# Routing weights that travel with the expert rows, in a fused state-space, retention and mixture-of-experts kernel on one core

## The chip, the cores and the metric

One core of a Trainium2 chip runs the whole program in one launch. The metric is the time of one execution in microseconds (us) on the device, and less is better.

## The reference

The input goes through a state-space layer, a retention layer with its own feed-forward network, and a mixture of experts, each added onto its own input. The change lies in the last of them. Each of the 3072 tokens (8 batches of 384, 256 wide) picks two of eight experts; an expert takes 960 tokens at most, and a token beyond that is dropped by that expert. A shared expert serves all tokens.

```python
scores = jax.nn.softmax(logits, axis=-1)
topk_w, topk_idx = jax.lax.top_k(scores, K)
topk_w = topk_w / (topk_w.sum(-1, keepdims=True) + 1e-20) * RSF
capacity = math.ceil(CF * N * K / E)
...
keep = (pos_tok < capacity).reshape(N, K)
topk_w = topk_w * keep.astype(topk_w.dtype)
comb = jnp.zeros((N, E), jnp.float32).at[jnp.arange(N)[:, None], topk_idx].add(topk_w)
...
eo = jnp.einsum('nei,ehi->neh', jax.nn.silu(g) * u, we_down)
y = jnp.einsum('neh,ne->nh', eo, comb)
sh = jax.nn.silu(x @ ws_gate.T) * (x @ ws_up.T) @ ws_down.T
return (y + sh).reshape(orig_shape)
```

## The kernel before

Each engine runs its own list of instructions in order, and semaphores join the lists. The parts that matter here follow one another like this.

**Router.** `router` (L1136) runs twice on VectorE, for batches 0 to 3 and then 4 to 7, each time cut into pieces between other work. `weights` makes the reciprocal of the sum of the two best scores. `place(k)` (L1182) finds the slot of each token's k-th choice in the table of expert rows, and at L1193 and L1194 its weight `wgt[k]`. Every `link` is an instruction that the next one waits for.

**Rows to the experts.** ScalarE writes the normalised rows of a batch into a staging buffer `ring` (L840, L1580). `stage_marks` (L1223) adds two marks behind the 256 numbers of a row: `home`, where its result is to go, and `who[0]`, the expert of its first choice. GpSimd sends them by indirect DMA to the table in HBM (`scatter`, L1230), six DMAs a batch. A row there is 272 numbers wide.

**Experts.** Eight experts of 960 rows, in 16 units of 480: unit 2e is the first half of expert e, unit 2e+1 the second. Step r of the loop (`units`, L1338) does these things, in this order:

- TensorE: `turn(r+1)` transposes the rows of the next unit out of `xin` (L1732), `hidden_e(r)` does 24 matmuls into `blocks`, `down_e(r-1)` writes 480 result rows into the one PSUM tile `rows` (L1704 to L1706). `down_e` waits until ScalarE has read the unit before out of that tile.
- ScalarE: `x_high_e(r+1)` (L1598) waits for `turn(r+1)`; `y_of(r-2)` (L1604) copies a unit's result rows from PSUM to `y_out` with one instruction of 120x1024 (L1609); then come two SiLUs (L1587).
- VectorE splits operands in two parts for the matmuls and multiplies gate by up.
- GpSimd, for each expert: once its rows are in `xin`, three small instructions over 120x8 marks (L1403, L1405, L1407) make the result addresses `out_row`; then, for each half, it waits for `y_of` and issues four scatters of 120 rows to `expert_out` in HBM (L1413).
- SyncE: `load_tokens(e)` (L1362) reloads `xin` (two buffers, 1 MB each) with the rows of expert e. Before e = 2 and later it waits until both units of expert e-2 are turned and GpSimd has made its `out_row`, since both read that buffer.

**End.** The eighth batch's shared expert is computed after the experts. When all scatters have landed, SyncE fetches each batch's two expert results a token with one gather (L1381). VectorE's `combine(b)` (L1480) multiplies them by the weights and adds them to `H`, with six instructions of 128x256 a batch (L1488); SyncE then stores the batch (L1384).

## Time and profile before

| what | value |
|---|---|
| median of 3 runs | 634.33 us (632.7 to 634.37) |
| the profiled execution's own time | 634.9 us |
| its span, first to last instruction | 633.2 us |
| mean granted TensorE clock | 0.899 of full |
| busy: TensorE, VectorE, ScalarE, GpSimd | 76%, 68%, 47%, 23% |
| of the chain that ended last: TensorE, VectorE, DMA, GpSimd, ScalarE | 40%, 13%, 10%, 8%, 5% |

The profiled execution lasted 1.7 us longer than its span, for what lies outside the first and the last instruction. Its own time is 0.6 us above the median. A busy share is an average over the span. The state-space part, the retention part, the 19 us laps of the expert loop and the drain at the end have different limits, so the chain of waits is to be read stretch by stretch.

### The profile page before, as it was taken

To read this page: it belongs to the slowest core of one execution; us is meant where nothing else is said; L and a number is where in the kernel's file an instruction comes from. 1 tells how busy PE (TensorE), PEld (TensorE's weight loads), DVE (VectorE), ACT (ScalarE), POOL (GpSimd) and SP (SyncE) were. 2 spreads that over 40 slices of the span, in tenths; PEclk is the share of its full clock that TensorE was granted. 3 is DMA by queue.
4 is the path that set the end of the run, shared out by engine and by line. 5 is a ranking of instruction groups with operands and counts; after the bars stand their busy time and mean duration, and the time that the engine had idled before them with its cause. 6 is when DMAs were issued, how large, how long until landed. Compare 5 with 4: busy or idle time off the path is not lost.

```text
span 633.2 us, 11864 instructions
## 1 busy us (share of the span) xinstructions
PE 484.3 (76%) x4596; PEld 458.4 (72%) x4596; DVE 431.1 (68%) x1106; ACT 300.4 (47%) x537; POOL 146.0 (23%) x169
## 2 busy tenths in 40 slices
PE   0034551459999999999988898997999999999930
PEld 0023441349999999999987888997998988889830
DVE  4999863665889879779677756643555655556367
ACT  1612112536778768767955555542333443343300
POOL 1000002000000000000002750771035645546600
PEclk9995555668999999999988999999999999999995
DMA  5997225306021033020010320227426444642188
GB/s 137 419 418 265 65 51 162 51 0 175 1 26 26 1 26 26 1 26 1 1 50 20 106 89 2 80 107 161 110 82 172 93 124 124 162 115 56 47 321 278
DMA packets 39194, 66.13 MB, mean 104 GB/s; under 512 B 13940, under 2 KB 30968, under 8 KB 38888
## 3 DMA queue, kind: packets, MB, share of 16 engines
q1 hardware_dynamic: 29496, 49.29, 25.1%
q0 software_dynamic: 8576, 16.01, 11.0%
q8 instruction: 33, 0.54, 0.4%
q10 hardware_dynamic: 1072, 0.15, 0.1%
q14 instruction: 17, 0.14, 0.1%
HBM read 32.69 MB, written 34.44 MB: 106 GB/s over the span
## 4 chain that ended last, share of the span: by engine, by line
PE 40%; DVE 13%; DMA 10%; issue 8%; POOL 8%; ACT 5%; POOLq 0%; DVEq 0%; SPq 0%; ACTq 0%
DMA xin<-expert_rows 7%; PE blocks L947 7%; PE blocks L949 6%; PE blocks L948 6%; POOL expert_out L1413 4%; POOL expert_rows L1234 3%; DVE H L1488 2%; PE blocks L1679 2%; PE blocks L1681 2%; PE blocks L1680 2%; PE rows L942 2%; PE turn L936 2%; PE turn L1732 2%; PE turn L947 1%; DMA ring<-expert_out 1%
## 5 line engine op out<-in xcount | busy, mean ns | idle before, releaser
L1413 POOL DMA_INDIRECT expert_out<-y_out,out_row x64 | 73.5, 1148 | 82.5 <-ACT y_out L1609 65.5
L1234 POOL DMA_INDIRECT expert_rows<-ring,slot_in x48 | 51.8, 1079 | 107.5 <-DVEq L731 73.3
L372 PE MATMUL psK<-pw_re,l 64*32 64x64 f32 x896 | 26.4, 307 | 64.1 <-DVE pw_im L319 38.5
L372 PEld LDWEIGHTS psK<-pw_re,l 64*32 64x32 f32 x896 | 18.1, 139 | 66.6 <-issue 66.6
L1587 ACT ACTIVATE silu_g<-blocks 128x384 f32<-128x384 f32 (+1 forms) x64 | 33.9, 530 | 64.5 <-PE blocks L1681 64.4
L1679 PE MATMUL blocks<-job_x_hi,sh_w 128*128 128x384 f32 x128 | 45.5, 356 | 7.4 <-DVE job_x_lo L1459 5.2
L1679 PE MATMUL blocks<-job_x_hi,ex_w 128*128 128x480 f32 x128 | 49.9, 390 | 0.0
L947 PE MATMUL blocks<-h_hi,w 128*128 128x384 f32 x128 | 45.1, 352 | 5.1 <-DVE w L591 4.6
L1681 PE MATMUL blocks<-job_x_hi,ex_w 128*128 128x480 f32 x128 | 48.9, 382 | 0.0
L1680 PE MATMUL blocks<-job_x_lo,ex_w 128*128 128x480 f32 x128 | 48.7, 380 | 0.0
L549 POOL DMA_DIRECT2D H<-in_ln_bias x8 | 10.5, 1313 | 158.1 <-ACT xn L772 158.1
L1443 DVE TENSOR_TENSOR act_a<-silu_g,blocks 128x384 f32<-128x384 f32 x32 | 17.7, 553 | 42.7 <-ACT silu_g L1587 42.6
L947 PE MATMUL blocks<-g_hi,w 128*128 128x384 f32 x128 | 45.1, 353 | 0.0
L800 ACT ACTIVATE g<-blocks,b 128x384 f32<-128x384 f32 x64 | 37.6, 587 | 14.6 <-PE blocks L949 14.6
L1680 PE MATMUL blocks<-job_x_lo,sh_w 128*128 128x384 f32 x128 | 44.4, 347 | 0.0
L1681 PE MATMUL blocks<-job_x_hi,sh_w 128*128 128x384 f32 x128 | 44.2, 345 | 0.0
L948 PE MATMUL blocks<-h_lo,w 128*128 128x384 f32 x128 | 44.0, 344 | 0.0
L949 PE MATMUL blocks<-h_hi,w 128*128 128x384 f32 x128 | 43.9, 343 | 0.0
L1598 ACT ACTIVATE job_x_hi<-turn 128x960 fp32r<-128x960 f32 x16 | 15.6, 974 | 57.9 <-PE turn L1732 57.9
L949 PE MATMUL blocks<-g_hi,w 128*128 128x384 f32 x128 | 43.0, 336 | 0.0
L948 PE MATMUL blocks<-g_lo,w 128*128 128x384 f32 x128 | 42.8, 335 | 0.0
L1465 DVE TENSOR_TENSOR job_x_lo<-turn,job_x_hi 128x960 fp32r<-128x960 f32 x16 | 18.5, 1157 | 33.1 <-ACT job_x_hi L1598 33.1
(234 smaller groups left out, 1515.9 us busy)
## 6 DMA issues: line engine op xcount, KB each, us to landing
expert_rows<-H SPq DMA_DIRECT2D x10, 816.0 KB, 19.2
xin<-expert_rows SPq DMA_DIRECT2D x8, 1020.0 KB, 7.8
raw<-in_ex_w SPq DMA_DIRECT2D x8, 768.0 KB, 9.5
expert_out<-H SPq DMA_DIRECT2D x7, 816.0 KB, 22.7
H<-in_ln_bias POOLq DMA_DIRECT2D x8, 384.0 KB, 7.4
out<-H SPq DMA_DIRECT2D x8, 384.0 KB, 6.7
raw<-in_raw_w SPq DMA_DIRECT2D x1, 2304.0 KB, 10.4
raw<-expert_out SPq DMA_DIRECT2D x3, 768.0 KB, 10.1
```

The costliest lines, as they stand in the source:

```text
L372: mm = pe.matmul(psK[32 * j:32 * j + 32, half, k % 4, g * NB:(g + 1) * NB], l4[o][r, slot, col].rearrange("p c a -> p (c a)"), (pw_re, pw_ ...
L800: A.activation(out, psF[:, f % 2, 0:SEQ], ACT.Gelu_apprx_tanh, bias=b1[:, f:f + 1]).then_inc(gelu, 1)
L947: T.matmul(out, w[0][cols_], act_hi, start=first, stop=False)
L948: T.matmul(out, w[0][cols_], act_lo, start=False, stop=False)
L949: return T.matmul(out, w[1][cols_], act_hi, start=False, stop=last)
L1234: G.indirect_dma_start(out=xs[:, :], out_offset=bass.IndirectOffsetOnAxis(ap=slot_in[:, k, b * TB + t:b * TB + t + 1], axis=0), in_=z_stag ...
L1413: G.indirect_dma_start(out=eo[:, :], out_offset=bass.IndirectOffsetOnAxis(ap=out_row[:, e, h * XT + t:h * XT + t + 1], axis=0), in_=y_out[ ...
L1465: V.tensor_tensor(x_lo[q][:], psX[:, :, 0:HALF], x_hi[q][:].bitcast(F32), ALU.subtract).then_inc(xlo_ready, 1)
L1587: A.activation(silu_g[par][:, 0:w], psGU[:, 2 * par, 0:w], ACT.Silu).then_inc(silu_ready, 1)
L1679: T.matmul(out, w[0][at], hi, start=first, stop=False)
L1680: T.matmul(out, w[0][at], lo, start=False, stop=False)
L1681: return T.matmul(out, w[1][at], hi, start=False, stop=last)
```

## The change

The router makes the weights at the end of `weights` and no longer multiplies them by `keep`; ScalarE waits for them (`weighed`) instead of for the counts before it stages rows. `stage_marks` writes two more marks, the two weights of the token, so a row carries them into the expert table. For each expert GpSimd forms `share` from the marks in `xin`, with five more small instructions: the first weight where the expert is the token's first choice, otherwise the second. `y_of` copies the result rows with four instructions of 120x256 in place of one of 120x1024, each with `share` as its per-row scale, and waits for `share_found`. SyncE's reload of `xin` also waits for the two products that read it (`parts_found`). `combine` adds the two halves of the gathered rows with two plain additions of 128x768. Left out of the diff: the parameter `weighed` of `router` and its two calls, and the making of `weighed`.

```diff
--- before.py
+++ after.py
@@ -541,7 +541,7 @@
             pool.wait_ge(homes_made, 1)
             G.tensor_copy(rt["home"][:], rt["home_i"][:]).then_inc(homes_made, 1)
             for x in ring:
-                G.memset(x[:, :, :, D + 2:XW], 0.0).then_inc(homes_made, 1)
+                G.memset(x[:, :, :, D + 4:XW], 0.0).then_inc(homes_made, 1)
             for f in range(B):
                 pool.wait_ge(x_ready, f + 1)
                 if f >= 1:
@@ -893,7 +893,7 @@
             jobs.x_high(0)
             jobs.shared_high(1)
             act.wait_ge(homes_made, 4)
-            act.wait_ge(counted, 1)
+            act.wait_ge(weighed, TOPK)
             z_staging(0)
             z_staging(1)
             n2_rows(B - 1)
@@ -1178,11 +1178,13 @@
         link(V.tensor_tensor(col(den), col(top[0]), col(top[1]), ALU.add))
         link(V.tensor_scalar(col(den), col(den), 1e-20, None, ALU.add))
         link(V.reciprocal(col(den), col(den)))
+        for k in range(TOPK):
+            V.tensor_tensor(col(wgt[k]), col(top[k]), col(den), ALU.mult).then_inc(weighed, 1)
 
     def place(k):
 
         dve.wait_ge(prefix, 1)
-        p, kp, w = col(pos[k]), col(keep[k]), col(wgt[k])
+        p, kp = col(pos[k]), col(keep[k])
         link(V.tensor_tensor(tmp, oh[k], ps[:, 0:n * NE].rearrange("p (t e) -> p t e", e=NE), ALU.mult))
         link(V.tensor_reduce(p, tmp, AX.X, ALU.add))
         link(V.tensor_scalar(kp, p, float(CAP), None, ALU.is_lt))
@@ -1190,8 +1192,6 @@
         link(V.scalar_tensor_tensor(out=p, in0=col(who[k]), scalar=-float(CAP), in1=p, op0=ALU.mult, op1=ALU.add))
         link(V.tensor_scalar(p, p, float(NE * CAP), None, ALU.add))
         link(V.tensor_tensor(p, p, kp, ALU.mult))
-        link(V.tensor_tensor(w, col(top[k]), col(den), ALU.mult))
-        link(V.tensor_tensor(w, w, kp, ALU.mult))
 
         link(V.tensor_scalar(kp, kp, -float(OUT_OF_RANGE), float(OUT_OF_RANGE), ALU.mult, ALU.add))
         link(V.tensor_tensor(rt["slot_in"][:, k, t0:t1], p, kp, ALU.add))
@@ -1222,7 +1222,7 @@
 
 def stage_marks(A, rt, b):
 
-    for c, x in ((D, rt["home"]), (D + 1, rt["who"][0])):
+    for c, x in ((D, rt["home"]), (D + 1, rt["who"][0]), (D + 2, rt["wgt"][0]), (D + 3, rt["wgt"][1])):
         a = A.activation(rt["ring"][b % 2][:, :, (b // 2) % 2, c], x[:, b * TB:(b + 1) * TB], ACT.Copy)
     return a
 
@@ -1291,6 +1291,7 @@
         first = sb("first", [XP, NE, 2 * XT])
         row = sb("row", [XP, NE, 2 * XT])
         out_row = sb("out_row", [XP, NE, 2 * XT], U32)
+        is_first, is_second, share0, share1, share = (sb(n, [XP, 2, 2 * XT]) for n in ("is_first", "is_second", "share0", "share1", "share"))
         y_out = [sb(f"y_out{q}", [XP, XT, D]) for q in range(2)]
 
         w_rows = TB * TOPK * D
@@ -1312,6 +1313,7 @@
         gath = [sem(f"gathered{b}") for b in range(B)]
         comb, stored = sem("combined"), sem("out_stored")
         first_found, row_found, out_found = sem("first_found"), sem("row_found"), sem("out_found")
+        order_found, other_found, parts_found, share_found = sem("order_found"), sem("other_found"), sem("parts_found"), sem("share_found")
         V, A, G, T = nc.vector, nc.scalar, nc.gpsimd, nc.tensor
         gate_up, rest = slice(0, 2 * DC * I_SH), slice(2 * DC * I_SH, W_SH)
         gate = lambda w, n: w[:, 0:DC * n].rearrange("p (k i) -> p k i", k=DC)
@@ -1364,6 +1366,7 @@
 
                     sp.wait_ge(turned, 2 * e - 2)
                     sp.wait_ge(out_found, e - 1)
+                    sp.wait_ge(parts_found, 2 * e - 2)
                 sp.dma_start(xin[q][:], xs_rows[e]).then_inc(xin_loaded[q], 16)
 
             sp.wait_ge(sh_lo, 2)
@@ -1380,7 +1383,7 @@
             for b in range(B):
                 sp.dma_start(rows_of[b].rearrange("p t k d -> p (t k d)"), eo_rows[b]).then_inc(gath[b], 16)
             for b in range(B):
-                sp.wait_ge(comb, TB * TOPK * (b + 1))
+                sp.wait_ge(comb, TOPK * (b + 1))
                 sp.dma_start(out[b].rearrange("(t p) d -> p t d", p=P), H[:, b * TB:(b + 1) * TB, :]).then_inc(stored, 16)
             sp.wait_ge(stored, 16 * B)
 
@@ -1405,6 +1408,14 @@
                 G.tensor_tensor(row[:, e, :], first[:, e, :], marks(D), ALU.add).then_inc(row_found, 1)
                 pool.wait_ge(row_found, e + 1)
                 G.tensor_copy(out_row[:, e, :], row[:, e, :]).then_inc(out_found, 1)
+                G.tensor_scalar(is_first[:, e % 2, :], marks(D + 1), float(NE - e), None, ALU.is_equal).then_inc(order_found, 1)
+                pool.wait_ge(order_found, e + 1)
+                G.tensor_scalar(is_second[:, e % 2, :], is_first[:, e % 2, :], -1.0, 1.0, ALU.mult, ALU.add).then_inc(other_found, 1)
+                G.tensor_tensor(share0[:, e % 2, :], is_first[:, e % 2, :], marks(D + 2), ALU.mult).then_inc(parts_found, 1)
+                pool.wait_ge(other_found, e + 1)
+                G.tensor_tensor(share1[:, e % 2, :], is_second[:, e % 2, :], marks(D + 3), ALU.mult).then_inc(parts_found, 1)
+                pool.wait_ge(parts_found, 2 * e + 2)
+                G.tensor_tensor(share[:, e % 2, :], share0[:, e % 2, :], share1[:, e % 2, :], ALU.add).then_inc(share_found, 1)
                 pool.wait_ge(out_found, e + 1)
                 for h in range(2):
                     u = 2 * e + h
@@ -1480,14 +1491,11 @@
             def combine(b):
                 dve.wait_ge(gath[b], 16)
                 dve.wait_ge(rows_read, job_s(b) + 1)
+                hb = H[:, b * TB:(b + 1) * TB, :]
                 for k in range(TOPK):
                     if k:
-                        dve.wait_ge(comb, TB * (TOPK * b + k))
-                    for t in range(TB):
-                        i = b * TB + t
-                        V.scalar_tensor_tensor(out=H[:, i, :], in0=rows_of[b][:, t, 1 - k, :], scalar=wgt[k][:, i:i + 1],
-                                               in1=H[:, i, :], op0=ALU.mult, op1=ALU.add).then_inc(comb, 1)
-
+                        dve.wait_ge(comb, TOPK * b + k)
+                    V.tensor_tensor(hb, hb, rows_of[b][:, :, k, :], ALU.add).then_inc(comb, 1)
 
             def blocks(b, at_block):
                 for j in range(SB):
@@ -1606,7 +1614,10 @@
                 act.wait_ge(rows_ready, job_e(i, r) + 1)
 
                 act.wait_ge(y_stored[r % 2], (i * 2 + r // 2) * (16 * XT))
-                A.activation(y_out[r % 2][:].rearrange("p t d -> p (t d)"), rowsO[0:XP, 0:XT * D], ACT.Copy).then_inc(rows_read, 1)
+                act.wait_ge(share_found, expert(i, r) + 1)
+                for t in range(XT):
+                    a = A.activation(y_out[r % 2][:, t, :], rowsO[0:XP, t * D:(t + 1) * D], ACT.Copy, scale=share[:, xin_of(r), r % 2 * XT + t:r % 2 * XT + t + 1])
+                a.then_inc(rows_read, 1)
 
             def a_high_s(b, j):
                 blk = block_s(b) + j
@@ -1635,7 +1646,7 @@
                 a_high_s(3, 0)
                 silu_s(3, 1)
                 a_high_s(3, 1)
-                act.wait_ge(counted, 1)
+                act.wait_ge(weighed, TOPK)
                 z_of(ROUTED_FIRST)
                 silu_s(3, 2)
                 a_high_s(3, 2)
```

On GpSimd, the marks and scatters of expert 0 in the expert loop. Rows give the line, the operation, output<-inputs, partitions x elements, and the semaphores waited for. Before:

```order
L1403 TENSOR_SCALAR first<-xin 120x8 [waits xin_loaded0]
L1405 TENSOR_TENSOR row<-first,xin 120x8 [waits first_found]
L1407 CAST out_row<-row 120x8 [waits row_found]
L1413 DMA expert_out<-y_out,out_row 6144x256 [waits rows_read,out_found]
L1413 DMA expert_out<-y_out,out_row 6144x256 x3
```

and after:

```order
L1406 TENSOR_SCALAR first<-xin 120x8 [waits xin_loaded0]
L1408 TENSOR_TENSOR row<-first,xin 120x8 [waits first_found]
L1410 CAST out_row<-row 120x8 [waits row_found]
L1411 TENSOR_SCALAR is_first<-xin 120x8
L1413 TENSOR_SCALAR is_second<-is_first 120x8 [waits order_found]
L1414 TENSOR_TENSOR share<-is_first,xin 120x8
L1416 TENSOR_TENSOR share<-is_second,xin 120x8 [waits other_found]
L1418 TENSOR_TENSOR share<-share 120x8 [waits parts_found]
L1424 DMA expert_out<-y_out,out_row 6144x256 [waits rows_read,out_found]
L1424 DMA expert_out<-y_out,out_row 6144x256 x3
```

Five instructions stand between the addresses and the scatters; SyncE's reload waits for the first four of them.

On ScalarE, one step of the expert loop. Before:

```order
L1598 ACTIVATE job_x_hi<-turn 128x960 [waits turned]
L1606 REGISTER_ALU
L1608 ISA [waits rows_ready]
L1609 ACTIVATE y_out<-rows 120x1024 [waits y_stored0]
L1584 ISA
```

and after:

```order
L1614 REGISTER_ALU
L1616 REGISTER_ALU [waits rows_ready]
L1617 REGISTER_ALU [waits y_stored0]
L1619 ACTIVATE y_out<-rows,share 120x256 [waits share_found]
L1619 ACTIVATE y_out<-rows,share 120x256 x3
L1592 ISA
```

The copy stays where it was, between `job_x_hi` and the SiLUs, in four pieces and with one more semaphore to wait for.

## Rows read from the trace of the kernel before

**Rows 1.** Chain of waits, one lap of the experts: start us, us, what.

```profile
480.77 7.92 DMA xin<-expert_rows
...
488.82 1.05 PE turn L1732 x8
...
492.61 0.34 POOL expert_out L1413
...
498.96 0.27 POOL first L1403
...
499.58 0.20 POOL out_row L1407
...
499.86 7.94 DMA xin<-expert_rows
```

**Rows 2.** Chain of waits, the last reload.

```profile
556.78 7.38 DMA xin<-expert_rows
```

**Rows 3.** Busy us of each engine by stretch, clock, DMA share, GB/s.

```profile
core 0: us, PE busy (x) PEld busy (x) DVE busy (x) ACT busy (x) POOL busy (x), PEclk, DMA share, GB/s
439.00:470.00 31.00, 30.78 (x191) 28.53 (x192) 17.41 (x24) 9.62 (x12) 4.82 (x7) 0.94 0.50 121
489.00:508.00 19.00, 17.92 (x113) 16.22 (x113) 11.10 (x15) 7.45 (x9) 10.10 (x11) 1.00 0.52 135
624.00:627.00 3.00, 0.00 (x0) 0.00 (x0) 2.96 (x8) 0.00 (x0) 0.00 (x0) 0.50 1.09 384
627.00:630.00 3.00, 0.00 (x0) 0.00 (x0) 2.86 (x7) 0.00 (x0) 0.00 (x0) 0.50 0.57 194
```

**Rows 4.** Time line of VectorE at the end; landings of the gathers.

```profile
611.48 2.59 DVE L1488 SCALAR_TENSOR_TENSOR H<-ring,wgt,H 128x256 f32<-128x256 f32 x6 [0.82 <-DMA ring<-expert_out]
...
626.48 0.95 DVE L1474 TENSOR_TENSOR H<-H,rows 128x768 f32<-128x768 f32 x1
627.53 2.59 DVE L1488 SCALAR_TENSOR_TENSOR H<-ex_w,wgt,H 128x256 f32<-128x256 f32 x6
...
DMA to landing us min/median/max: 4.3/10.7/17.2
```

**Rows 5.** Time line of VectorE, the second router.

```profile
391.46 0.17 DVE L1193 TENSOR_TENSOR wgt<-top,r_den 128x12 f32<-128x12 f32 x1
```

**Rows 6.** Time line of ScalarE, staging of batch 4.

```profile
386.22 1.57 ACT L1580 ACTIVATE ring<-H,nmz,rz 128x256 f32<-128x256 f32 x3
387.70 0.19 ACT L1226 ACTIVATE ring<-home 128x3 f32<-128x3 f32 x1
```

**Rows 7.** ScalarE groups by form: count, busy us, mean ns, idle before.

```profile
L1609 ACT ACTIVATE y_out<-rows 120x1024 f32<-120x1024 f32 x16 | 16.4, 1025 | 7.0 <-PE rows L1706 7.0
L1587 ACT ACTIVATE silu_g<-blocks 128x384 f32<-128x384 f32 x32 | 15.6, 488 | 25.9 <-PE blocks L1681 25.8
...
L792 ACT ACTIVATE th<-turn,cols 128x384 f32<-128x384 f32 x16 | 8.4, 579 | 24.7 <-PE turn L949 24.7
...
L203 ACT ACTIVATE k_out<-psK 128x256 f32<-128x256 f32 x16 | 5.3, 378 | 29.9 <-PE psK L372 29.9
```

**Rows 8.** GpSimd, one line of the marks: shortest, median, longest ns.

```profile
L1405 POOL TENSOR_TENSOR row<-first,xin x8: 198/201/562, 439.6 to 589.5; 120x8 f32<-120x8 f32 x8
```

**Rows 9.** Time line of ScalarE, the copy of unit 14.

```profile
590.38 1.02 ACT L1609 ACTIVATE y_out<-rows 120x1024 f32<-120x1024 f32 x1 [2.25 <-PE rows L1706]
```

**Rows 10.** Time line of GpSimd after the last reload.

```profile
590.15 0.19 POOL L1407 CAST out_row<-row 120x8 uint32<-120x8 f32 x1
592.30 1.06 POOL L1413 DMA_INDIRECT expert_out<-y_out,out_row  x1 [1.96 <-ACT y_out L1609]
```

**Rows 11.** Time line, TensorE: start us, us, instruction, idle before, releaser.

```profile
397.04 0.44 PE L1679 MATMUL blocks<-job_x_hi,sh_w 128*128 128x384 f32 x1 [2.05 <-DVE job_x_lo L1459]
...
439.22 1.04 PE L1732 MATMUL turn<-ident,xin 120*128 120x120 f32 x8 [3.68 <-DMA xin<-expert_rows]
...
564.29 1.03 PE L1732 MATMUL turn<-ident,xin 120*128 120x120 f32 x8 [0.48 <-DMA xin<-expert_rows]
```

More of the change, by code:

```diff
@@ L496, in attention @@
         masks_made, route_step, r_exp, prefix = sem("masks_made"), sem("route_first"), sem("r_exp_first"), sem("prefix_first")
-        counted = per["counted"]
+        counted, weighed = per["counted"], sem("weighed_first")
         routed, z_rows = per["routed"], per["z_rows"]
@@ L644, in link @@
                 dve.wait_ge(route_step, links[0])
-            scores, shares, best, weights, place = router(V, dve, link, rt, 0, ROUTED_FIRST * TB, psX[:, 1, :], r_exp, counted, prefix)
+            scores, shares, best, weights, place = router(V, dve, link, rt, 0, ROUTED_FIRST * TB, psX[:, 1, :], r_exp, counted, weighed, prefix)
             def step(j):
@@ L1133, in route_buffers, with router @@
         ring=[sb(f"ring{q}", [P, TB, TOPK, XW]) for q in range(2)])
-def router(V, dve, link, rt, t0, t1, ps, exp_done, counted, prefix):
+def router(V, dve, link, rt, t0, t1, ps, exp_done, counted, weighed, prefix):
     n = t1 - t0
@@ L1301, in experts @@
         ex_hi, ex_lo = sem("ex_hi"), sem("ex_lo")
-        route, r_exp, counted, prefix = sem("route"), sem("r_exp"), sem("counted"), sem("prefix")
+        route, r_exp, counted, weighed, prefix = sem("route"), sem("r_exp"), sem("counted"), sem("weighed"), sem("prefix")
         routed, z_rows = sem("routed"), sem("z_rows")
@@ L1424, in link @@
                 dve.wait_ge(route, n[0])
-            scores, shares, best, weights, place = router(V, dve, link, rt, ROUTED_FIRST * TB, NT, psX[:, 1, :], r_exp, counted, prefix)
+            scores, shares, best, weights, place = router(V, dve, link, rt, ROUTED_FIRST * TB, NT, psX[:, 1, :], r_exp, counted, weighed, prefix)
             def hidden(blk, par, at, w):
```

## The prediction

> **What bounds the kernel now.** I read three views. The chain of waits comes first. In the expert loop it does not run through TensorE's matmuls. One lap of it is [rows 1]: a reload of `xin` is issued at 480.77 and lands 7.92 us later; TensorE turns the rows at 488.82; ScalarE, in order, does `job_x_hi` and then the copy `y_out` of a unit that was ready long before; GpSimd starts four scatters of it at 492.61, then the three marks instructions from 498.96; and 0.08 us behind the last of them the next reload goes out, at 499.86. That is 19.09 us for one expert. The chain has five such reloads, for experts 3 to 7; the fifth is issued at 556.78 [rows 2]. The second view is busy time by stretch [rows 3]: in a lap TensorE is busy for 17.92 of 19.00 us at full clock. So its work has 1.08 us to spare, all of it spent waiting for the reload. What makes the lap longer makes the kernel longer, one for one, and nothing has to be used up first.
>
> The third is VectorE's time line at the end [rows 4]. From 611.48 it runs the combination without a pause: six instructions of 128x256 in 2.59 us a batch, the addition of batch 7 at 626.48 and the last batch from 627.53 to 630.12. Beside it the DMA engines are just as full: their share is 1.09 from 624 to 627 and falls to 0.57 only after that [rows 3]. Two resources are used up there, so relief for one is worth less than it looks.
>
> **Router and staging: -0.8 us.** `place` loses two linked instructions, the first of them at 391.46 for 0.17 us [rows 5] with a start-to-start step of 0.2. Two calls of `place` in each of two routers make 8 of them, 1.6 us. Both routers lie on VectorE where the chain goes through it, and the slots of the second release the 24 scatters ahead of the first expert. Added are two unlinked instructions in each `weights`, about 0.1 us each where they overlap: 0.4 us. ScalarE stages batch 4 from 386.22 and must now wait for the weights, which I put 1 us later; each batch has two more marks of 0.19 us, half overlapped [rows 6]. Most of this falls where ScalarE waits for TensorE anyway; I charge 0.4. The bounds are -1.6 (all added work hidden) and +0.5 (the late staging delays the SiLU behind it in full). -1.6 + 0.4 + 0.4 = -0.8.
>
> **The copy out of PSUM, on the lap: +0.55 us.** One instruction of 120x1024 takes 1.025 us. A copy of 256 columns out of PSUM without a per-row operand takes 0.378 (`k_out`). What a per-row operand costs is read from two other forms out of PSUM, both 128x384: 0.488 without one (`silu_g`), 0.579 with one (`th`), so 0.09 [rows 7]. A piece is then 0.47 us. Neighbours overlap by about 0.1: three of 256 columns take 1.57 us, and the next instruction starts after 1.48 [rows 6]. Four pieces: 3 x 0.37 + 0.47 = 1.58, against 1.03. Bounds: with pieces like `k_out` 4 x 0.378 - 3 x 0.09 = 1.24 (+0.2), and with pieces like those of the staging, 0.49 apart, 2.06 (+1.0).
>
> The Trainium skill speaks against cutting the copy up: its page "VectorE: DVE Perf Modes", section "The TRN2 errata", puts a fixed cost on every instruction of ScalarE (172 cycles at 1.2 GHz, plus one a column, where the source is PSUM) and advises tiles of 512 or more. By it a piece would be an estimated 0.36 us and the four, one behind the other, 1.43 against 1.00: +0.43 where I take +0.55. The trace has 1.025 and 0.378 for these two sizes and so bears the rule out.
>
> **Five more instructions on GpSimd, four of them ahead of the reload: +1.0 us.** The reload now waits until both products that read `xin` are made. An instruction of the marks takes 0.20 us at the median [rows 8], and with its wait a linked one comes 0.27 to 0.35 behind the one before: the last of the three starts at 499.58, 0.62 after the first [rows 1]. `is_first`, `is_second` and `share1` are a chain, 0.30 us each; `share0` runs beside them and adds 0.1. That is 1.0. Bounds: 0.8, if `is_first` starts under `out_row`; and 1.3, if all four are a chain. The fifth instruction, `share`, comes after the reload's release and matters only to the next copy.
>
> **Laps.** 0.55 + 1.0 = 1.55 us, five times: **+7.75**. Bounds 5 x 1.0 = 5.0 and 5 x 2.3 = 11.5. The other half's copy, of unit 2e, comes 9 us after the turn; it will now wait for `share` and delay two SiLUs by some 2 us. TensorE needs these only for the unit behind the next turn, so inside a lap I cost that at nothing. What covers it is TensorE's own 5 us of matmuls and 3 us of `down_e`.
>
> **The end of the expert loop: +2.8 us.** Here the cover is gone. The copy of unit 14 starts at 590.38, released by TensorE [rows 9], and the address marks of expert 7 are done at 590.34 [rows 10]: there is no slack between the two. Now the scatters of unit 13 end some 0.9 us later, since the copies ahead are longer and unit 12's waits for its shares; behind them come the three old marks, then 1.3 us of new ones, until the copy of unit 14 may start, 2.2 us late. It takes 0.55 longer. GpSimd's scatters from 592.30 on [rows 10], eight in a row, move by 2.8 us, and with them the gathers. Bounds: 1.2 (two longer copies alone) and 4.4.
>
> **The combination: -1.9 us.** A batch is two instructions of 128x768. The addition of that shape takes 0.95 us [rows 4], so a batch takes 1.85 instead of 2.5. Over eight batches that would be 5.2 us, but the gathers cap it. The eighth is issued at about 607.4 and lands 17.2 us later [rows 4], at 624.6. Behind it: the end of batch 6, the addition of batch 7 and its combination, until 627.4. That is 2.7 us before today's 630.1. Then the stores: the same bytes have to go, the engines are full until 627 today and have about 1.7 + 1.2 us of full work left. Packed tightly they end 1.9 us earlier. I take the smaller. Bounds: -2.7 and -1.0.
>
> **Sum.** -0.8 + 7.75 + 2.8 - 1.9 = +7.85 us. On the profiled execution's 634.9 that is 642.8; it stands 0.6 us above the median of the runs, so I predict 642.2. The bounds together are +1.9 and +15.4.
>
> **Rivals.**
>
> *Small instructions overlap almost wholly (faster).* If the pieces and the marks hide under one another so well that a lap grows by 0.3 us or less, the end and the router win: 5 x 0.3 + 0.5 - 1.6 - 2.7 = -2.3, so 632.0. It decides at 0.4 us a lap, where laps and loop end (about 5 + 2 of them) equal 0.8 + 1.9. For it: the 1.08 us of today are little. Against it: three chained instructions of GpSimd already take 0.8 us [rows 1]. Chance 0.03.
>
> *A light lap.* Both terms at their lower bound, 1.0 a lap: -0.8 + 5.0 + 1.8 - 2.2 = +3.8, so 638.1. Chance 0.13.
>
> *A heavy lap.* Pieces 0.49 apart and marks in one chain, some of them slowed by VectorE: one took 0.56 us instead of 0.20 [rows 8]. 2.3 a lap: -0.8 + 11.5 + 4.4 - 1.5 = +13.6, so 647.9. Chance 0.17. The skill's "GPSIMD Engine Reference", section "Architecture", has GpSimd and VectorE share the read port of the SBUF. That one row of eight agrees; at 0.36 us for each of the four new instructions a lap would grow by 1.4 us more.
>
> *The end gives nothing,* since the DMA engines were the bound: 642.2 + 1.9 = 644.1. Chance 0.08.
>
> *TensorE's clock falls.* Its wait in a lap grows from 1.08 to 2.6 us. An idle time of 2.05 us (before 397.04) did no harm; after one of 3.68 (before 439.22) [rows 11] the granted clock was 0.94 in the 31 us that follow [rows 3], so about 3.7 us at 1.2 instead of 2.4 GHz, which loses 1.9 us of work. In a lap the 2.6 us of waiting cover that; behind the last reload nothing does: +1.9, so 644.1. Chance 0.09.
>
> **Chances.** My forecast keeps 0.50. All cases but the first are slower by more than 0.3%, about the least that a measurement of this kernel tells from no change (1.9 us). I put 0.03 on faster, 0.03 on no difference (below the light lap) and 0.94 on slower. The range is 637.5 to 648.0: it takes in the light and the heavy lap and leaves out the ends of the bounds.
>
> **What would show it.** In the changed profile: reloads 20.6 us apart; TensorE waiting about 2.6 us at the turn after each (it was 0.48 at the last [rows 11]); four pieces of 0.47 us, 1.6 in all; about 1.9 us from the start of the first mark to the reload, instead of 0.9; the copy of unit 14 released by GpSimd, no longer by TensorE; VectorE idle between batches at the end, waiting for gathers. I am wrong in the main step if the reloads stay 19.1 us apart, or if TensorE's waits do not grow by what the laps do.

## The result

The changed kernel takes 643.17 us (median, 639.81 to 646.48) against 634.03 (632.7 to 634.37) for the kernel before: 1.0148 times as long, 95% interval 1.0093 to 1.0203, so slower by 9.1 us. The profiled execution took 643.28 us; its span is 641.5 us, 8.3 more than before. That is near the forecast of 642.2, but by the trace two terms of its sum were wrong and cancelled: the laps gained 1.7 us less than forecast, and the combination gave back nothing where 1.9 us were forecast. A third, the router's, came out right in this execution and in no other of a kernel with that edit.

### The profile of the changed kernel

The chain of waits, the lap from the reload for expert 3 to the next (start us, us, what), answers to [rows 1]:

```profile
481.09 8.09 DMA xin<-expert_rows
...
489.30 1.20 PE turn L1743 x8
...
491.39 1.57 ACT y_out L1619 x4
...
497.70 1.94 POOL expert_out L1424
...
499.70 0.28 POOL first L1406
...
500.07 0.56 POOL row L1408
...
500.96 0.25 POOL is_first L1411
...
501.92 7.80 DMA xin<-expert_rows
```

GpSimd's time line in the lap that follows (start us, us, engine, line, instruction, in brackets the idle time before and who ended it):

```profile
514.18 0.99 POOL L1424 DMA_INDIRECT expert_out<-y_out,out_row  x1 [4.59 <-ACT y_out L1619]
...
516.78 1.94 POOL L1424 DMA_INDIRECT expert_out<-y_out,out_row  x1 [0.30 <-issue]
519.02 1.00 POOL L1424 DMA_INDIRECT expert_out<-y_out,out_row  x1 [0.30 <-issue]
520.09 0.26 POOL L1406 TENSOR_SCALAR first<-xin 120x8 f32<-120x8 f32 x1
...
521.92 0.20 POOL L1418 TENSOR_TENSOR share<-share 120x8 f32<-120x8 f32 x1
```

What VectorE did meanwhile, in the first lap and in the second:

```profile
497.01 1.74 DVE L1489 TENSOR_TENSOR ex_w<-raw,ex_w 128x1536 fp32r<-128x1536 f32 x1
...
516.09 1.75 DVE L1489 TENSOR_TENSOR ex_w<-raw,ex_w 128x1536 fp32r<-128x1536 f32 x1
```

The lap falls into four pieces. In the second one the reload (501.92) is followed by the turn after 7.92 us, by the first scatter 4.34 later, by the first mark 5.91 later, and the next reload goes out 1.84 behind that, at 521.93: 20.01 us. The same pieces before are 8.05, 3.79, 6.35 and 0.90, 19.09 in all [rows 1]. So a lap at full clock gained 0.55 by the copy and 0.94 by the marks, and lost 0.44 in the scatters and 0.13 in the landing of the reload. The 0.44 are one scatter, the one that meets VectorE's subtraction of 128x1536 (`ex_w`). Before, in the lap of [rows 1]:

```profile
494.96 1.75 DVE L1478 TENSOR_TENSOR ex_w<-raw,ex_w 128x1536 fp32r<-128x1536 f32 x1
```

```profile
495.21 2.37 POOL L1413 DMA_INDIRECT expert_out<-y_out,out_row  x1 [0.30 <-issue]
```

There the scatter starts 0.25 us behind the subtraction and takes 2.37 us. In the changed kernel the longer copy moves the scatters later: this one starts 0.69 us behind the subtraction (516.78 and 516.09) and takes 1.94.

Busy time between the turns of four laps (window, its length, busy us of PE, PEld, DVE, ACT, POOL, granted clock, DMA share, GB/s), beside [rows 3], and TensorE's waits at the turns, beside [rows 11]:

```profile
489.20:509.74 20.54, 19.55 (x112) 17.57 (x112) 10.94 (x15) 8.53 (x15) 11.00 (x16) 0.92 0.48 118
509.74:529.64 19.90, 18.02 (x112) 16.32 (x112) 11.29 (x15) 8.54 (x15) 10.62 (x16) 1.00 0.51 134
529.64:549.98 20.34, 19.52 (x112) 17.51 (x112) 10.88 (x15) 8.53 (x15) 11.08 (x16) 0.92 0.47 118
549.98:569.55 19.57, 18.01 (x112) 16.30 (x112) 11.29 (x15) 8.53 (x15) 10.46 (x16) 1.00 0.53 140
```

```profile
489.30 1.19 PE L1743 MATMUL turn<-ident,xin 120*128 120x120 f32 x8 [2.27 <-DMA xin<-expert_rows]
...
509.84 1.04 PE L1743 MATMUL turn<-ident,xin 120*128 120x120 f32 x8 [0.99 <-DMA xin<-expert_rows]
...
529.74 1.04 PE L1743 MATMUL turn<-ident,xin 120*128 120x120 f32 x8 [1.88 <-DMA xin<-expert_rows]
...
550.08 1.03 PE L1743 MATMUL turn<-ident,xin 120*128 120x120 f32 x8 [0.82 <-DMA xin<-expert_rows]
...
569.65 1.03 PE L1743 MATMUL turn<-ident,xin 120*128 120x120 f32 x8 [1.57 <-DMA xin<-expert_rows]
```

After a wait of 2.27 or 1.88 us the granted clock of the lap is 0.92, and TensorE is busy for 19.5 us with the matmuls that otherwise take 18.0. In such a lap its products come later, and so does VectorE's subtraction: at 497.01 it meets the fourth scatter, and the work behind it a mark (0.56 us instead of 0.20). The lap then takes 20.83 or 20.35 us instead of 20.01 or 19.73, and the next wait is short. Of the 0.82 us between the first two laps 0.38 lie in the marks, 0.29 in the landing of the reload and 0.14 behind a slower turn (1.19 us instead of 1.04). The reloads go out at 481.09, 501.92, 521.93, 542.28 and 562.01, 20.23 us apart in the mean. The turn of unit 14 comes at 569.65, 5.36 us later than before [rows 11].

The router's place, ScalarE's time line, answers to [rows 6] and to the form of [rows 7] that was cut up:

```profile
387.06 1.59 ACT L1588 ACTIVATE ring<-H,nmz,rz 128x256 f32<-128x256 f32 x3 [0.79 <-DVE wgt L1182]
...
470.95 1.57 ACT L1619 ACTIVATE y_out<-rows,share 120x256 f32<-120x256 f32 x4
```

Staging of batch 4 now waits for VectorE's weights, 0.84 us later than before. The copy of unit 1 stood at 471.67 and is at 470.95: the chain enters the laps 0.72 us earlier. The two executions stand within 0.05 us of each other where the second router starts on its weights (`r_den`, the first instruction on the sum of the two best scores, at 386.15 before, at 386.10 here). That they do is partly chance, as no_share and before_copy_first_weights show below.

The end of the loop, on ScalarE, TensorE and GpSimd, answers to [rows 9, 10]:

```profile
597.23 1.57 ACT L1619 ACTIVATE y_out<-rows,share 120x256 f32<-120x256 f32 x4 [3.70 <-POOL share L1418]
603.57 1.57 ACT L1619 ACTIVATE y_out<-rows,share 120x256 f32<-120x256 f32 x4 [4.78 <-PE rows L1717]
```

```profile
598.94 0.35 PE L1715 MATMUL rows<-ex_w,a_hi 128*120 128x256 f32 x1 [3.21 <-ACT y_out L1619]
```

```profile
599.70 1.07 POOL L1424 DMA_INDIRECT expert_out<-y_out,out_row  x1 [2.59 <-ACT y_out L1619]
...
605.97 0.99 POOL L1424 DMA_INDIRECT expert_out<-y_out,out_row  x1 [1.28 <-ACT y_out L1619]
...
609.88 1.00 POOL L1424 DMA_INDIRECT expert_out<-y_out,out_row  x1 [0.30 <-issue]
```

The copy of unit 14 is released by GpSimd's `share`, as forecast. What was not forecast is the second wait: `down_e` of unit 15 needs the `rows` that this copy reads, so it starts only at 598.94, its copy at 603.57, and GpSimd's eight scatters are no longer in a row. The last scatter was at 601.58 and is at 609.88, 8.30 us later, 2.94 more than the turn of unit 14.

The combination, on VectorE, beside [rows 4]:

```profile
616.40 3.81 DVE L1498 TENSOR_TENSOR H<-H,ring 128x768 f32<-128x768 f32 x4 [2.17 <-DMA ring<-expert_out]
621.77 5.72 DVE L1498 TENSOR_TENSOR H<-H,raw 128x768 f32<-128x768 f32 x6 [1.55 <-DMA raw<-expert_out]
...
631.08 1.95 DVE L1498 TENSOR_TENSOR H<-H,ex_w 128x768 f32<-128x768 f32 x2 [1.71 <-DMA ex_w<-expert_out]
...
634.00 1.95 DVE L1498 TENSOR_TENSOR H<-H,ex_w 128x768 f32<-128x768 f32 x2
```

VectorE does what was forecast: it waits for gathers, and its last instruction ends at 635.95, 2.5 us earlier than before when both are counted from the last scatter. But from the last scatter to the end of the span it is 31.6 us in either kernel. Busy time of the whole stretch from the first gather's issue, and of half microseconds at its end, of the changed kernel and then of the kernel before (last columns: DMA share, GB/s):

```profile
612.07:641.50 29.43, 4.58 (x36) 4.38 (x36) 17.49 (x20) 0.95 (x2) 0.00 (x0) 0.69 0.87 321
637.50:638.00 0.50, 0.00 (x0) 0.00 (x0) 0.00 (x0) 0.00 (x0) 0.00 (x0) 0.50 1.03 350
638.50:639.00 0.50, 0.00 (x0) 0.00 (x0) 0.00 (x0) 0.00 (x0) 0.00 (x0) 0.50 0.07 25
639.50:640.00 0.50, 0.00 (x0) 0.00 (x0) 0.00 (x0) 0.00 (x0) 0.00 (x0) 0.50 0.06 23
```

```profile
603.73:633.20 29.47, 4.57 (x36) 4.37 (x36) 22.29 (x52) 0.52 (x1) 0.00 (x0) 0.69 0.87 321
630.00:630.50 0.50, 0.00 (x0) 0.00 (x0) 0.12 (x1) 0.00 (x0) 0.00 (x0) 0.50 0.07 25
631.50:632.00 0.50, 0.00 (x0) 0.00 (x0) 0.00 (x0) 0.00 (x0) 0.00 (x0) 0.50 1.04 356
```

Both stretches have nearly the same length, the same share and the same GB/s. A share of 0.07 at 25 GB/s is what one DMA engine of the 16 gives (1/16 is 0.06). Before, the share stays at 0.06 to 0.08 from 629.2 to 630.7, while VectorE makes the last batch: one engine still has a backlog, and the last store comes behind it. Now the last store is issued at 635.98, fifteen engines are done about 638.2, and one goes on alone until about 640.8, some 2.6 us. In the last 10 us of either kernel no half microsecond has a share below that of one engine until the last store has all but landed. That it is the same engine throughout is the reading that fits, but the rows do not name it. What VectorE gave back, this engine could not.

### The profile page after: what moved, and what is told of

Its sections match the earlier page's. It is cut to its first block, busy times and chain, and to the rows that moved or that the text cites. A ratio compares the mean times of both kernels' runs of the same rounds, so it can differ in the third digit from the quotient of the medians.

```text
span 641.5 us, 11937 instructions
## 1 busy us (share of the span) xinstructions
PE 488.6 (76%) x4596; PEld 461.8 (72%) x4596; DVE 426.5 (66%) x1070; ACT 310.8 (48%) x601; POOL 150.8 (23%) x209
## 2 busy tenths in 40 slices
DMA packets 39196, 66.14 MB, mean 103 GB/s; under 512 B 13940, under 2 KB 30968, under 8 KB 38888
## 4 chain that ended last, share of the span: by engine, by line
PE 37%; DMA 11%; DVE 10%; POOL 10%; issue 9%; ACT 5%; SPq 0%; POOLq 0%; ACTq 0%; DVEq 0%
DMA xin<-expert_rows 7%; PE blocks L947 6%; PE blocks L949 6%; PE blocks L948 6%; POOL expert_out L1424 5%; POOL expert_rows L1234 3%; DMA ex_w<-expert_out 2%; ACT y_out L1619 2%; PE rows L942 2%; PE turn L936 2%; PE blocks L1690 2%; PE turn L1743 2%; PE blocks L1691 2%; PE blocks L1692 2%; PE turn L947 1%
## 5 line engine op out<-in xcount | busy, mean ns | idle before, releaser
L1424 POOL DMA_INDIRECT expert_out<-y_out,out_row x64 | 70.3, 1099 | 84.9 <-ACT y_out L1619 69.6
L1690 PE MATMUL blocks<-job_x_hi,ex_w 128*128 128x480 f32 x128 | 51.3, 401 | 0.0
L1692 PE MATMUL blocks<-job_x_hi,ex_w 128*128 128x480 f32 x128 | 50.0, 390 | 0.0
```

What stands on the lines that cost most here:

```text
L1424: G.indirect_dma_start(out=eo[:, :], out_offset=bass.IndirectOffsetOnAxis(ap=out_row[:, e, h * XT + t:h * XT + t + 1], axis=0), in_=y_out[ ...
L1690: T.matmul(out, w[0][at], hi, start=first, stop=False)
L1692: return T.matmul(out, w[1][at], hi, start=False, stop=last)
```

## The experiments

Each was timed against the kernel before on the same chip. Beside the ratio stands what its trace says of the loop alone: the time from the first reload of `xin` (431.44 before) to the last scatter (601.58), 170.1 us in the kernel before, 179.2 in the changed one and 176.9 in a second profiled execution of it (changed_again). This leaves out the front of the program, which is not equally long in all profiled executions: the last copies `k_out`, in a stretch that no edit touches, start between 95.50 and 98.45 us.

**copy_whole**: the changed kernel with the copy as one instruction and without the scale.

```diff
-                for t in range(XT):
-                    a = A.activation(y_out[r % 2][:, t, :], rowsO[0:XP, t * D:(t + 1) * D], ACT.Copy, scale=share[:, xin_of(r), r % 2 * XT + t:r % 2 * XT + t + 1])
-                a.then_inc(rows_read, 1)
+                A.activation(y_out[r % 2][:].rearrange("p t d -> p (t d)"), rowsO[0:XP, 0:XT * D], ACT.Copy).then_inc(rows_read, 1)
```

> The changed kernel, with the copy out of PSUM as one instruction of 120x1024 again, without the scale (the weights are left out of the result; the shares are still computed and waited for). Theory (the lap is a chain through the copy): each lap and both copies behind the last reload shrink by 0.55 us, together about 3.9, so about 639.3 us on a chip where the changed kernel takes 643.2, ratio to before about 1.008; laps of about 19.7 us. Rival (the laps are long because TensorE's clock falls, not because of the copy): no more than 1 us less than the changed kernel, 642 to 643, laps of 20.2 as before. Rival (GpSimd's marks alone set the lap): no difference either.

640.88 us, ratio 1.0114 (1.0081 to 1.0147); loop 175.9 us, laps of 19.93 in the mean. I had expected 1.008 and laps of 19.7 us: most of the loss stays when the copy is whole. In its laps at full clock the scatter under the subtraction takes 2.37 to 2.39 us again.

**no_share**: the four pieces stay, the scale is constant, and GpSimd's five new instructions and the waits for them are gone.

```diff
-                    sp.wait_ge(parts_found, 2 * e - 2)
...
+            G.memset(share[:], 1.0).then_inc(share_found, 1)
...
-                act.wait_ge(share_found, expert(i, r) + 1)
+                act.wait_ge(share_found, 1)
```

> The changed kernel without GpSimd's five share instructions and without the waits for them; the four pieces of the copy take their scale from a tile that is set to 1.0 once (the weights are left out of the result). Theory: each lap loses 0.94 us, the end of the loop 1.3 to 2, together some 6 to 7 us: about 637 us, ratio to before 1.004 to 1.006, laps of 19.3 us, and the copy of a first half is no longer released by GpSimd. Rival (the five instructions are hidden, the copy alone costs): 642 to 643.

637.01 us, ratio 1.0052 (1.0032 to 1.0072). Its laps are 19.03 us, those of the kernel before 19.0; its loop takes 170.5 us. The copy in four pieces alone costs a lap nothing: 0.55 us longer, and the scatter behind it 0.44 shorter. The five instructions and their waits are the other 6 to 9 us of the loop.

By the ratio this run is 3.3 us over before (2.0 to 4.6), and that is not in the loop. Its trace has 1.2 of them ahead of the loop. From the first router's `r_den` (323.09; 321.65 before) to the first reload (434.05; 431.44 before) it takes 110.96 us, where the kernel before takes 109.79. Of the ten profiled executions with the new router, nine take 109.92 to 110.96 there, and their granted TensorE clock from 360 to 380 us is 0.83. The four with the old router take 109.10 to 109.80, with a clock of 1.00. The first profiled execution of the changed kernel alone took 108.42, with 0.91. The other 2 us or so are not placed.

**plain_adds_alone**: the kernel before with nothing but the new combination.

```diff
-                        V.scalar_tensor_tensor(out=H[:, i, :], in0=rows_of[b][:, t, 1 - k, :], scalar=wgt[k][:, i:i + 1],
-                                               in1=H[:, i, :], op0=ALU.mult, op1=ALU.add).then_inc(comb, 1)
+                    V.tensor_tensor(hb, hb, rows_of[b][:, :, k, :], ALU.add).then_inc(comb, 1)
```

> The kernel before with only the combination changed: two plain additions of 128x768 a batch (the weights are left out of the result). Theory (the DMA engines bound the end): VectorE ends some 2.5 us earlier, but the last store then takes some 5 us to land in place of 2.6, and the time is that of before within 0.7 us, 633.5 to 634.3, ratio 0.999 to 1.001. Rival (VectorE bounds the end, and something else took the gain in the changed kernel): 631.3 to 632.1, ratio 0.996 to 0.997.

633.49 us, ratio 0.9985 (0.9961 to 1.001): no difference. In its trace the span ends 29.6 us after the first gather's issue, and VectorE's last instruction 24.0 after it (26.4 before). The cheaper combination buys nothing by itself.

**half_gather**: the changed kernel, in which the gathers fetch one of the two results.

```diff
-                sp.dma_start(rows_of[b].rearrange("p t k d -> p (t k d)"), eo_rows[b]).then_inc(gath[b], 16)
+                sp.dma_start(rows_of[b][:, :, 0, :], eo_rows[b].rearrange("p (t k d) -> p t k d", t=TB, k=TOPK)[:, :, 0, :]).then_inc(gath[b], 16)
```

> The changed kernel with the gathers at the end fetching only the first of a token's two results, which is then added twice (the second result is left out): 3.1 MB less over the DMA engines, the same work on VectorE. Theory (the DMA engines bound the end): 3.1 MB at the 415 GB/s of that stretch are 7.6 us; VectorE's 16 us of additions then bound it, so the end shortens by 5.5 to 7 us: 636 to 638 us, ratio to before 1.003 to 1.006, and the last store lands in less than 3 us. Rival (VectorE bounds the end of the changed kernel): no difference, 643.

637.20 us, ratio 1.0072 (1.0043 to 1.01), a little above the ratio expected, with the loop as long as in `changed_again`. Its end:

```profile
609.11:633.40 24.29, 4.58 (x36) 4.38 (x36) 17.16 (x20) 0.52 (x1) 0.00 (x0) 0.71 0.78 260
...
630.00:630.50 0.50, 0.00 (x0) 0.00 (x0) 0.47 (x1) 0.00 (x0) 0.00 (x0) 0.50 0.00 0
```

The stretch shrinks from 29.4 to 24.3 us and no engine is left with a backlog ahead of the last store. The whole execution moves 63.00 MB instead of 66.14, in more packets (41244 instead of 39196). With plain_adds_alone this shows what bounds the combination: the bytes, not VectorE and not the number of packets. My expectation took 415 GB/s for the stretch; the changed kernel's row has 321.

**changed_again**: the changed kernel as it is.

> The changed kernel once more, not edited: its time and its laps beside the other three on one chip. 641 to 645 us, ratio to before 1.012 to 1.017. Theory (a wait of TensorE of about 1.9 us or more before the turn is followed by a lap at a lower granted clock, and one below 1.6 is not): laps with a mean clock near 0.91 come behind such waits and are 0.4 to 0.8 us longer than their neighbours. Rival (the clock has no part in it): laps all alike within 0.2 us.

642.64 us, ratio 1.0161 (1.0133 to 1.0189). Only the first of its laps has a lower clock (0.92, after a wait of 2.15 us); it takes 20.62 us, the others 19.72, 19.82 and 19.70. Waits of 1.86 and 1.82 us did not bring the clock down here, one of 1.88 in the first execution did. In copy_whole a lap behind a wait of 1.82 us has 0.92 and one behind 2.01 us has 1.00. So the length of the wait alone does not decide it. A lap with the low clock is about 0.3 to 1.1 us longer than the others, and how many laps have it differs from one execution to the next.

**marks_kept**: the changed kernel, in which one copy takes the three new marks out of `xin`, and the reload waits for that instead of the products.

```diff
-                    sp.wait_ge(parts_found, 2 * e - 2)
+                    sp.wait_ge(kept_made, e - 1)
...
+                G.tensor_copy(kept[:, e % 2, :, :], xin[e % 2][:, :, D + 1:D + 4]).then_inc(kept_made, 1)
```

> The changed kernel with one more GpSimd instruction per expert, which copies the three marks that the shares need to a tile of their own; the shares are made from it, and the reload waits for that one instruction in place of the first four of the five. Theory (what costs is that the reload waits, not that GpSimd works): the reload goes out 0.94 - 0.3 = 0.65 us sooner after the marks, laps shrink by that to about 19.6 us, and with some 0.3 us more ahead of the last copies the kernel takes 2.5 to 3.3 us less than the changed one, about 640.3. Rival (GpSimd's time is what costs): 0.3 us a lap more than the changed kernel, 643.5 to 645.

639.61 us, ratio 1.0096 (1.0065 to 1.0127), 3.0 us less than changed_again, as expected; laps of 18.9 to 19.3 us, against 19.6 expected; TensorE waits 0.7 to 1.1 us, its clock stays 1.00. The loop takes 174.8 us. The laps are back at those of before, the end of the loop is not: the copy of unit 14 still waits for `share`. So the instructions ahead of the reload are what lengthened the laps; they are a third to a half of the loss.

**before_copy_first**: the kernel before with the copy of two units ago as the first thing of a step, ahead of `job_x_hi`.

```diff
             def step(i, r):
+                if exists(i, r - 2):
+                    y_of(i, r - 2)
                 if exists(i, r + 1):
...
-                if exists(i, r - 2):
-                    y_of(i, r - 2)
```

> The kernel before with one order changed on ScalarE: in a step the copy of the unit two before stands ahead of job_x_hi, so it no longer waits behind the turn of the next unit. Theory (the lap is reload, turn, job_x_hi, copy, scatters, marks, reload, and its copy waits only because ScalarE works in order): the scatters and the marks run during the reload, the reloads are issued up to 3 us earlier than they are needed, TensorE stops waiting for them, and a lap falls to TensorE's 17.95 us: five laps give back 0.5 to 1.1 each, about 4.5, so about 629.5 us, ratio 0.993. Rival (the chain was a coincidence and the loop is bound by something that TensorE or the DMA engines need anyway): 633 to 634.5. Rival (the earlier copy delays job_x_hi behind it, and so TensorE): slower than before.

629.46 us, ratio 0.9936 (0.9916 to 0.9955). The reloads are 17.8 us apart, TensorE is busy for 19.00 of 19.00 us (489 to 508, [rows 3]) and never waits for a reload: the chain of [rows 1] is broken, and TensorE's matmuls are the bound. This bears out that the loop was held by the reload.

**changed_copy_first**: the same edit in the changed kernel.

> The changed kernel with the one order that helped the kernel before: the copy of the unit two before stands ahead of job_x_hi. Theory: the reload was landing 1.5 us early there, and the change takes 0.55 + 0.94 us of that, so TensorE waits little or not at all and a lap stays at 17.8 to 18.1 us; what is left of the change's cost is the end of the loop, +2 to +3 us, less 0.7 in the router: 630.5 to 632.5 us, ratio to before 0.994 to 0.998. Rival (the five instructions and the longer copy cost in themselves, wherever they stand): some 8 us above the kernel before with the same order, 637 to 638.

636.64 us, ratio 1.0052 (1.0031 to 1.0072). My expectation failed; the number of the rival was nearer. ScalarE's and GpSimd's time lines:

```profile
483.23 1.57 ACT L1619 ACTIVATE y_out<-rows,share 120x256 f32<-120x256 f32 x4 [4.25 <-POOL share L1418]
484.67 0.99 ACT L1606 ACTIVATE job_x_hi<-turn 128x960 fp32r<-128x960 f32 x1
```

```profile
478.67 2.06 POOL L1424 DMA_INDIRECT expert_out<-y_out,out_row  x1 [0.30 <-issue]
480.79 0.28 POOL L1406 TENSOR_SCALAR first<-xin 120x8 f32<-120x8 f32 x1
```

Put ahead of `job_x_hi`, the copy holds it up while it waits for `share`, which is made last on GpSimd, behind four scatters and seven marks. The turn of unit 14 comes at 563.45 instead of 560.82 in before_copy_first (the first reload goes out at 433.62 and 433.54), and the end of the loop adds the same double wait as in the changed kernel. I had thought of the reload only; the wait of ScalarE is a second link between the two engines.

**changed_marks_early**: the changed kernel with all marks of expert e+1 between the two units' scatters of expert e, one unit earlier.

```diff
-            for e in range(NE):
+            def find(e):
...
+            find(0)
+            for e in range(NE):
                 pool.wait_ge(out_found, e + 1)
                 for h in range(2):
+                    if h == 1 and e + 1 < NE:
+                        find(e + 1)
```

> The changed kernel with GpSimd's eight marks instructions of expert e+1 moved from behind the scatters of expert e's second half to between its two halves; nothing is added or left out. Theory (the place of the marks on the way to the reload and to the next copy costs, not their work): the reloads go out many us before they are needed, TensorE does not wait for them, laps fall to 17.8 to 18 us, and the shares of expert 7 are there when the copy of unit 14 wants them, so the end of the loop costs 0.6 to 1.1 us more than before: 628.5 to 630 us, ratio to before 0.992 to 0.995. Rival (the five instructions and the longer copy cost wherever they stand): 637 or more.

630.35 us, ratio 0.9945 (0.9927 to 0.9963). GpSimd at the end of its loop:

```profile
584.84 1.00 POOL L1429 DMA_INDIRECT expert_out<-y_out,out_row  x1 [2.45 <-ACT y_out L1624]
...
590.06 1.01 POOL L1429 DMA_INDIRECT expert_out<-y_out,out_row  x1 [0.30 <-issue]
...
594.13 1.00 POOL L1429 DMA_INDIRECT expert_out<-y_out,out_row  x1 [0.30 <-issue]
```

The eight scatters run in a row again; no turn waits for a reload; the loop takes 165.0 us. With all five instructions, all four pieces and all products ahead of the reload still in place, the loss turns into a gain. So the marks cost by their place, not by their number.

**before_marks_early**, **before_copy_first_weights** and **all_three**: the same move in the kernel before; before_copy_first with the normalised weights made once, ahead of `place`; and both moves with that.

```diff
+        for k in range(TOPK):
+            V.tensor_tensor(col(wgt[k]), col(top[k]), col(den), ALU.mult).then_inc(weighed, 1)
...
-        link(V.tensor_tensor(w, col(top[k]), col(den), ALU.mult))
-        link(V.tensor_tensor(w, w, kp, ALU.mult))
```

> The kernel before with its three marks instructions moved in the same way. Theory: the reload is off the path here too, and the kernel takes what it took with the copy first, 629 to 630 us, ratio 0.992 to 0.995; the changed kernel with early marks then stands within 1 us of it. Rival (a reload beside the scatters and the weights' load is slowed, and TensorE still waits for it): 632 to 634.

> The kernel before with the copy first, and with the router's part of the change alone: the weights are made at the end of weights, unlinked and without keep, and multiply in the combination as before. Theory: the router's part is worth 0.7 us by itself, 8 linked instructions of 0.2 us less 4 unlinked ones: 628.3 to 629.3 us, ratio 0.991 to 0.993. Rival (nothing, since the 24 scatters wait for something else): 629.5, ratio 0.9936.

> The kernel before with the copy first, the marks early and the router's part of the change. Theory: copy first and marks early remove the same wait, so together they are worth no more than one of them, but the last copy may go out a little sooner: 628 to 629.3 us, ratio 0.990 to 0.993. Rival (they add up): below 626.

629.13 us, ratio 0.9924 (0.9899 to 0.995); 628.88, 0.993 (0.9906 to 0.9954); 629.92, 0.994 (0.992 to 0.9959). The loops take 164.5, 164.5 and 164.4 us, as in before_copy_first (164.5). Once the reload is off the path, a second remedy for it buys nothing; all_three missed its expectation. The router's 0.7 us can't be told from no change. The traces say why. From the second router's `r_den` to the first reload the old router takes 45.28 or 45.29 us in all four executions, the new one 44.72 and 44.73 in the last two runs here, and 44.59 to 44.62 in the changed kernel and its variants: 0.6 to 0.7 are won there, every time. But from the first router's `r_den` the same two runs take 110.05 and 110.00 us, against 109.78 in before_copy_first and 109.80 in before_marks_early. What is won is lost ahead of it, in the stretch where TensorE's granted clock is lower (no_share). Each of these runs beats both kernels; none is told apart from the others.

## Why the forecast held, and where it did not

**What bounds the kernel: right.** The reload's chain was the bound of the lap (before_copy_first, before_marks_early), and all that was put into it showed.

**Router, -0.8:** -0.72 on the profiled chain, and 0.6 to 0.7 less behind the second router's `r_den` in all ten executions with the edit. As a term of the whole it did not hold. From the first router's `r_den` to the first reload nine of the ten take 0.1 to 1.2 us more than the 109.79 of before, and only the profiled execution of the result takes 1.4 less. The forecast left out that TensorE's clock there could change: from 360 to 380 us it is 0.83 in the nine, 0.91 in the one and 1.00 before. The timed runs show no gain either.

**The marks, +1.0 a lap: right**, 0.94, and marks_kept takes it away again.

**The copy, +0.55 a lap: right as a duration** (1.57 us against 1.58 forecast), **wrong as a term of the lap.** The step that failed is that GpSimd's scatters behind the copy stay as long as they were. They now start 0.44 us later against VectorE's subtraction (0.69 us behind it instead of 0.25) and lose 0.44 (no_share: laps as before). By the rule of the Trainium skill that was weighed there ("VectorE: DVE Perf Modes", section "The TRN2 errata") the difference would be an estimated 0.43 us; measured is 0.54.

**The laps, +7.75: +6.1** (5.36 + 0.72). Five times 0.44 are 2.2 us less; the laps at the lower clock gave a part of it back. Of the clock's rival the mechanism was seen, its place was not: the clock fell inside laps, whose waits took up TensorE's longer work, and what it cost came in part in the landing of the reload and the rest through VectorE and GpSimd. From the turn of unit 14 to 600 us the clock was 0.99, so the rival's +1.9 did not appear.

**The end of the loop, +2.8: 2.94.** The sum came out right by luck; its parts were not right, since `down_e` of unit 15 waits for the copy of unit 14.

**The combination, -1.9: 0.** This step failed, and the rival "the end gives nothing" was right. I read the DMA share as one resource and took its fall to 0.57 from 627 on [rows 3] for slack that a tighter packing could use. It is a mean over 16 engines, and by the half microseconds above the one that ended last had no slack.

Sum by the trace: -0.72 + 6.08 + 2.94 + 0.0 = +8.3 us, the difference of the spans of these two executions. It is one sample: the loop is 9.1 us longer here and 6.8 in changed_again. The medians give 9.1 and 9.4 us; 8.3 lies inside the interval of the first (5.9 to 12.9) and just below that of the second (8.4 to 12.0).

What stays open: the times of most edited kernels lie 1 to 3 us above what their loops say, and with the new router the stretch ahead of the loop has only 0.1 to 1.2 of them; why TensorE's clock is lower there with the new router; and why one DMA engine has more to do than the others.

## What to carry to other kernels

Work added to an engine costs what it puts ahead of the release of the slowest chain; ask first whether it can be made a step earlier, for here the same change costs 1.5% with the marks in one place and about 0.2% with them a step earlier (0.9945 against 0.9924 for the kernel before with the same move, which their intervals do not tell apart). A wait added to an in-order engine (ScalarE's for `share`) is a second link, which decides as soon as the first is cut. A DMA share below 1 is slack only if every engine has some: look at half microseconds ahead of the end for a share of one sixteenth. One profiled execution can agree with a term by chance: measure the same stretch, between the same two instructions, in every trace that has the edit.

## What the runs showed of the hardware

- A scatter of GpSimd takes 1.00 us alone and mostly 1.92 to 2.39 beside VectorE's 128x1536 subtraction; a mark of 120x8 then takes 0.55 to 0.56 instead of 0.20. The Trainium skill's "GPSIMD Engine Reference", section "Architecture", has the two engines share the SBUF's read port; these rows agree. I had priced this for the new marks only, not that an edit could also move the scatters out of it.
- TensorE's granted clock was 0.92 in laps after waits of 2.27, 2.15, 1.92 (half_gather), 1.88 and 1.82 us (copy_whole), but 1.00 after others of 2.01 (copy_whole), 1.88, 1.86 and 1.82. From 360 to 380 us it was 1.00 in all four executions with the old router and 0.83 or 0.91 in all ten with the new one.
- Issue of a store on SP takes 0.37 to 0.87 us before and up to 3.68 us in the changed kernel. With the gathers halved it takes at most 1.01.
- In the first stage (40 to 110 us) the granted clock of whole executions is 0.53 to 0.54 or 1.00, whatever the kernel; TensorE is busy for 27 or 28 of 70 us there. The last copies `k_out` start at 97.06 us with 1.00 (changed kernel) and at 96.03 and 97.97 with 0.53 and 0.54 (before, copy_whole), so the clock does not set the length of this stretch.
